# Six middle halves of the second layer written out in a row instead of looped in three pairs

## The chip, the cores and the metric

The kernel runs on one core of a Trainium2 chip. The metric is the device time of one launch in microseconds (us); lower is better. A core has a tensor engine for matrix products (PE; its weight loads, shown as PEld, overlap the products), a vector engine (DVE), a scalar engine (ACT), a general engine (POOL, GpSimd) and an engine that here only issues transfers (SP). Each of the five runs its own instruction stream, and they meet through semaphores. In an instruction stream some instructions are handled by the engine's sequencer alone: waits, register arithmetic and branches. In the profile they carry the queue's name, as in PEldq or DVEq.

## What is computed

Two cross-attention layers on the same activations, batch 8, 512 positions, 640 channels, 20 heads of 32, with a context of 77 tokens of 1024 features. The second layer treats the last 4 tokens as image tokens and adds a similarity term to their logits:

```python
# layer 0
q, k, v = heads(x @ Wq.T), heads(ctx @ Wk.T), heads(ctx @ Wv.T)
x = merge(softmax(q @ k^T * scale) @ v) @ Wo.T + bo + x
# layer 1: text = ctx[:, :73], ip = ctx[:, 73:]
probs_t = softmax(q @ k_t^T * scale);  text_out = probs_t @ v_t
qsem    = l2norm(probs_t @ text);      sem = qsem @ l2norm(ip)^T
probs_ip = softmax(q @ k_ip^T * scale + 0.5 * sem) * mask
x = (text_out + probs_ip @ v_ip) @ W_out + b_out + x
```

(The 77 context tokens leave no image tokens in layer 0.)

## The kernel before

`context_block` first makes the keys, values and Gram matrices of both layers from the context and writes them to DRAM; `attention_block` does the rest. Products that need more than one pass are done as high and low parts (`x_hl`, `q_hl`, `o_hl`, `wq_hl`, `wo_hl`: three passes per product).

`attention_block` is a software pipeline over units n = 0 to 16, each called a half here. Units 0 to 7 are the batches in layer 0 and units 8 to 15 the same batches in layer 1; unit 16 only drains. The function `half(n, par, cur, prev, nxt)`, one version per engine, emits the instructions of one unit in 10 slots: query projection of batch n in slots 0 to 4 (L1279, `a_proj_ps<-x_hl,wq_hl`), output projection of batch n-1 in slots 5 to 9 (L1279, `a_proj_ps<-a_o_hl,wo_hl`), and beside them scores (L1198, `a_s_ps`), transposes of the probabilities (L1221, `a_t_ps`), in layer 1 two Gram products for each transpose (L1237, `a_t_ps` and `a_g_ps`), and the product with the values (L1256, `a_o_ps`). `par` is the parity of n and picks the buffers of two; `cur`, `prev` and `nxt` are the layers of the batches n, n-1 and n+1.

ACT evacuates and exponentiates, DVE does maxima, sums, products (L1084, `a_prod`) and the low parts, POOL scales probabilities (L822), takes the power -0.5 (L830) and the low part of the next x (L814), and SP issues all transfers of this block. The order of the work is written out by hand: the function `schedule` calls `half` in the same way on every engine. It holds two device loops, `engine.Fori`: L673 over the pairs (2, 3) and (4, 5), and L679 over the pairs (9, 10), (11, 12) and (13, 14). Inside a loop n is a register expression, `2 * pair + B + 1`, so semaphore targets such as `10 * m + i + 1` and DRAM addresses such as `keys[layer][g, rows, :, m - B * layer]` are computed with register instructions on the engine that needs them, and each engine ends a pass with its own compare and branch. Units 0, 1, 6, 7, 8, 15 and 16 are written out, with plain numbers. Some waits are emitted only if n is a plain number (`isinstance(m, int)`): the transposes' wait on `ones_set` for m equal to B, and in `load_x` the count of `out_done` that is waited for is `ring_count(m - B, par, k)` with a plain number, 320 without.

Of the kernel before, what the change touches and what calls it, by code (L numbers as in the profile page):

```python
# [31 lines left out]
B, S, C, E_CTX, L = 8, 512, 640, 1024, 77  # L32
# [553 lines left out]
def attention_block(nc, xs, split_weights, bias, keys, values, mask, values_ip, gram, wq_hl, wo_hl, x_hl, stores):  # L586
# [7 lines left out]
    with ExitStack() as ctx:  # L594
# [72 lines left out]
        def schedule(engine, half):  # L667

            half(0, 0, 0, None, 0)
            half(1, 1, 0, 0, 0)
            with engine.Fori(0, (B - 4) // 2) as pair:  # L673
                half(2 * pair + 2, 0, 0, 0, 0)
                half(2 * pair + 3, 1, 0, 0, 0)
            half(B - 2, 0, 0, 0, 0)
            half(B - 1, 1, 0, 0, 1)
            half(B, 0, 1, 0, 1)
            with engine.Fori(0, (B - 2) // 2) as pair:  # L679
                half(2 * pair + B + 1, 1, 1, 1, 1)  # L680
                half(2 * pair + B + 2, 0, 1, 1, 1)
            half(2 * B - 1, 1, 1, 1, None)
            half(2 * B, 0, None, 1, None)

# [169 lines left out]
        def _(sp):  # L854
# [12 lines left out]
            def half(n, par, cur, prev, nxt):  # L867
# [49 lines left out]
                if has_prev:  # L917
                    store_out(sp, n - 1, 1 - par, G - 1, prev)

            schedule(sp, half)  # L920
            for r in range(2):
                sp.wait_ge(out_done[r], 16 * (2 * B * G // 2))

        @block.gpsimd
        def _(pool):
            for zeros in (val, gm):
                nc.gpsimd.memset(zeros[:], 0.0).then_inc(zeroed, 1)
            nc.gpsimd.memset(neg_half[:], -0.5).then_inc(consts, 1)
            nc.gpsimd.memset(pip[:], 0.0).then_inc(consts, 1)
            nc.gpsimd.memset(ident[:], 0.0).then_inc(ident_0, 1)  # L930
            pool.wait_ge(ident_0, 1)
            nc.gpsimd.affine_select(out=ident[:], in_=ident[:], compare_op=ALU.not_equal, fill=1.0, base=0,
                                    pattern=[[-1, P]], channel_multiplier=1).then_inc(consts, 1)

            wait_context_stores(pool)
            nc.gpsimd.memset(e[:, :, NT * GL:E_ROW], 0.0).then_inc(consts, 1)

            def half(n, par, cur, prev, nxt):
                for slot in range(SLOTS):
                    a = (n, par, cur, prev, slot)  # L940
                    if u := norm_unit(*a):
                        ip_logits(pool, *u)
                    if u := s_unit(*a):
                        normalise(pool, *u)
                    if (u := of(*a, lag=6, count=G, stride=2, layers=(0,))) and isinstance(u[0], int) and u[0] == B - 1:


                        pool.wait_ge(t_ready, 10 * u[0] + 2 * u[2] + 2)
                        nc.gpsimd.memset(e_v[u[2]][:, :, :, L_TEXT:L], 1.0).then_inc(ones_set, 1)
                    if slot >= 5 and nxt is not None:  # L950
                        split_x_lo(pool, n + 1, slot - 5, 1 - par)

            schedule(pool, half)

        @block.scalar
        def _(act):
# [67 lines left out]
            def evac_o(m, mp, g, layer):  # L1024
                act.wait_ge(pv_ready, G * m + g + 1)
                nc.scalar.activation(o_hl[mp][:, 0, g, :], o_ps[:], ACT.Copy).then_inc(o_hi, 1)  # L1026

            schedule(act, half)

        @block.vector  # L1030
# [376 lines left out]
```

## Time and profile before

| | us |
|---|---|
| median of 3 runs | 1265.66 |
| lowest and highest | 1264.2 and 1268.33 |
| the profiled execution, its time | 1263.7 |
| its span, first to last instruction | 1261.9 |

| engine | busy us | share of the span |
|---|---|---|
| PE | 1232.8 | 98% |
| PEld | 1029.9 | 82% |
| DVE | 750.5 | 59% |
| ACT | 630.4 | 50% |
| POOL | 445.9 | 35% |

A share of busy time is an average over the stages; where an engine is idle inside a stage is read from the timeline of that engine. Matmul ends are modelled, so the starts of matmul groups are the safer clock. The granted tensor clock is 0.997 over the span. Instructions are themselves fetched from DRAM while the program runs; the profile lists those packets as two queues of kind "instruction", one with packets of 16 KB (q8: 61 packets, 1.00 MB) and one with packets of mostly 8 KB (q14: 62 packets, 0.51 MB).

### The profile page before, as it was taken

What the parts mean: (1) busy time and instruction counts of PE and PEld (TensorE: products, weight loads), DVE (VectorE), ACT (ScalarE), POOL (GpSimd) and SP (SyncE); (2) the same over time, 40 slices, a digit from 0 to 9 for tenths busy, and PEclk for the clock granted to TensorE, in tenths of its full rate; (3) what the DMA queues carried; (4) which work ended last, traced back from release to release, by engine and by line L of the source; (5) the groups of instructions that cost most, each with busy time, mean ns of one, the idle gap of its engine ahead of it and who ended that gap; (6) DMA issues with size and microseconds to landing.
All of it is one profiled execution on the core that took longest, in us unless ns stands there. A gap on an engine that the chain in (4) does not pass through costs nothing.

```text
span 1261.9 us, 23618 instructions
## 1 busy us (share of the span) xinstructions
PE 1232.8 (98%) x7742; PEld 1029.9 (82%) x7742; DVE 750.5 (59%) x1363; ACT 630.4 (50%) x2013; POOL 445.9 (35%) x391
## 2 busy tenths in 40 slices
PE   8999998999999999999999999999999999999987
PEld 8999986877787778777788888878888788888865
DVE  4324367666666666666546666666666666666664
ACT  4323325444444444444565556656565556666541
POOL 1200015233332323233334454544545444354341
PEclk9999999999999999999999999999999999999998
DMA  6788622132231313134424131222313123130121
GB/s 226 238 312 284 258 62 61 49 102 74 85 98 52 101 47 116 46 100 133 136 73 142 44 92 40 69 66 56 92 42 89 28 57 92 43 90 25 52 86 44
DMA packets 105354, 123.08 MB, mean 98 GB/s; under 512 B 43579, under 2 KB 69163, under 8 KB 104975
## 3 DMA queue, kind: packets, MB, share of 16 engines
q1 hardware_dynamic: 101551, 104.80, 27.7%
q0 software_dynamic: 3680, 16.78, 3.8%
q8 instruction: 61, 1.00, 0.3%
q14 instruction: 62, 0.51, 0.1%
HBM read 82.95 MB, written 37.26 MB: 95 GB/s over the span
## 4 chain that ended last, share of the span: by engine, by line
PE 68%; issue 16%; POOL 10%; ACT 2%; DVE 2%; DMA 1%; SPq 1%; POOLq 0%; DVEq 0%; ACTq 0%
PE a_proj_ps L1279 30%; PE a_t_ps L1221 8%; PE a_s_ps L1198 8%; PE ups L495 6%; PE ups L498 6%; POOL a_rnorm L830 5%; PE a_o_ps L1256 5%; POOL x_hl L814 2%; PE a_g_ps L1237 2%; PE a_t_ps L1237 2%; POOL a_e L822 2%; ACT a_e L1012 1%; PE mps L572 1%; PE a_s_ps L1279 1%; POOL a_dot L833 1%
## 5 line engine op out<-in xcount | busy, mean ns | idle before, releaser
L822 POOL TENSOR_TENSOR a_e<-a_e,a_den 128x616 f32<-128x616 f32 (+1 forms) x160 | 191.2, 1195 | 579.3 <-DVE a_den L1072 579.3
L1279 PE MATMUL a_proj_ps<-x_hl,wq_hl 128*128 128x512 f32 x1200 | 304.9, 398 | 1.4 <-PEq L139 1.4
L1279 PE MATMUL a_proj_ps<-a_o_hl,wo_hl 128*128 128x512 f32 x1155 | 293.4, 399 | 1.4 <-DVE a_o_hl L1038 1.4
L1279 PEld LDWEIGHTS a_proj_ps<-x_hl,wq_hl 128*128 128x128 f32 x1200 | 216.8, 188 | 59.3 <-issue 15.1
L1279 PEld LDWEIGHTS a_proj_ps<-a_o_hl,wo_hl 128*128 128x128 f32 x1155 | 209.8, 189 | 55.3 <-issue 14.3
L985 ACT ACTIVATE a_pT<-a_t_ps 96x1024 f32<-96x1024 f32 x160 | 163.4, 1021 | 150.4 <-PE a_t_ps L1221 87.8
L1012 ACT ACTIVATE a_e<-a_s_ps,a_row_max 128x73 f32<-128x73 f32 x640 | 194.2, 337 | 0.0
L1198 PE MATMUL a_s_ps<-a_key_bd,a_q_hl 128*128 128x308 f32 x960 | 174.3, 317 | 4.5 <-issue 2.1
L1221 PEld LDWEIGHTS a_t_ps<-a_ident,a_e 128*96 128x96 f32 x1280 | 141.7, 126 | 41.0 <-issue 30.2
L1221 PE MATMUL a_t_ps<-a_ident,a_e 128*96 128x128 f32 x1280 | 167.4, 274 | 2.1 <-ACT a_pT L985 2.1
L1198 PEld LDWEIGHTS a_s_ps<-a_key_bd,a_q_hl 128*128 128x128 f32 x960 | 139.4, 189 | 13.7 <-issue 8.7
L1012 ACT ACTIVATION_READ_ACCUMULATOR a_e<-a_s_ps,a_row_max 128x1 f32 x640 | 142.8, 223 | 0.0
L830 POOL TENSOR_TENSOR a_rnorm<-a_norm,a_neg_half 128x16 f32<-128x16 f32 x40 | 116.4, 2911 | 56.8 <-DVE a_norm L1095 56.2
L994 ACT ACTIVATE a_e<-a_e 128x616 f32<-128x616 f32 x80 | 57.5, 719 | 131.1 <-DVE a_e L1054 131.1
L1052 DVE TENSOR_REDUCE a_row_max<-a_s_ps 128x8 f32<-128x616 f32 x80 | 63.8, 798 | 79.3 <-PE a_s_ps L1198 79.2
L814 POOL TENSOR_TENSOR x_hl<-a_xraw,x_hl 128x512 fp32r<-128x512 f32 x75 | 96.3, 1284 | 0.0
L1256 PE MATMUL a_o_ps<-a_pT,a_val 96*32 96x512 f32 (+1 forms) x640 | 85.2, 604 | 8.4 <-issue 4.7
L1237 PEld LDWEIGHTS a_t_ps<-a_gm,a_pT 96*128 96x128 f32 x640 | 83.7, 191 | 9.1 <-ACT a_pT L985 2.7
L1237 PEld LDWEIGHTS a_g_ps<-a_gm,a_pT 96*128 96x128 f32 x640 | 83.1, 191 | 6.0 <-DVE a_prod L1084 0.2
L1060 DVE TENSOR_REDUCE a_den<-a_e 128x8 f32<-128x616 f32 x80 | 63.6, 795 | 40.1 <-ACT a_e L994 40.1
L1084 DVE TENSOR_TENSOR a_prod<-a_t_ps,a_e 128x308 f32<-128x308 f32 x80 | 38.3, 479 | 80.8 <-PE a_t_ps L1237 80.6
L1038 DVE TENSOR_TENSOR a_o_hl<-a_o_ps,a_o_hl 128x512 fp32r<-128x512 f32 x80 | 54.9, 686 | 51.9 <-ACT a_o_hl L1026 51.9
(103 smaller groups left out, 1364.4 us busy)
## 6 DMA issues: line engine op xcount, KB each, us to landing
a_res<-xT SPq DMA_DIRECT2D x40, 256.0 KB, 3.0
x1T<-a_outs SPq DMA_DIRECT2D x40, 256.0 KB, 3.2
a_xraw<-x1T SPq DMA_DIRECT2D x40, 256.0 KB, 2.8
a_xraw<-xT SPq DMA_DIRECT2D x35, 256.0 KB, 2.8
a_res<-x1T SPq DMA_DIRECT2D x35, 256.0 KB, 3.0
outT<-a_outs SPq DMA_DIRECT2D x35, 256.0 KB, 3.1
keys<-kst SPq DMA_DIRECT2D x20, 308.0 KB, 3.4
a_key_bd<-keys SPq DMA_DIRECT2D x320, 19.2 KB, 2.2
```

Of the source, the lines that this page charges most:

```text
L495: return nc.tensor.matmul(bank[:, 0:HALF], w[:, a, k, m * P - c0:(m + 1) * P - c0], chl[:, b, k, h * HALF:(h + 1) * HALF], **flags)
L498: return nc.tensor.matmul(bank[0:n, 0:VC], chl[:, b, k, u[1] * P:u[1] * P + n], w[:, a, k, 0:VC], **flags)
L814: nc.gpsimd.tensor_tensor(x_hl[:, 1, k, :], xraw[(par * KC + k) % 2][:], x_hl[:, 0, k, :].bitcast(F32), ALU.subtract).then_inc(x_lo, 1)
L822: nc.gpsimd.tensor_tensor(v, v, r.unsqueeze(3).to_broadcast([P, 2, HG, keys_of(layer)]), ALU.mult).then_inc(prob_done, 1)
L830: nc.gpsimd.tensor_tensor(rnorm[:], norm2[:], neg_half[:], ALU.pow).then_inc(rnorm_done, 1)
L985: nc.scalar.activation(buf[0:WIN, 2 * hp:2 * hp + 2, :], t_ps[0:WIN], ACT.Copy).then_inc(t_copied, 1)
L1012: ex = nc.scalar.activation(e_v[g][:, 2 * tp + b, h, 0:L_TEXT], s_ps[:, b, h * L:h * L + L_TEXT], ACT.Exp, bias=row_max[:, k:k + 1], accum ...
L1198: mm = nc.tensor.matmul(s_ps[:, b, 0:GL], q_hl[:, a, g, t * P:(t + 1) * P], key_bd[:, w, g, :], start=(a == w == 0), stop=(a == 1))
L1221: mm = nc.tensor.transpose(t_ps[0:WIN, hh, t * P:(t + 1) * P], e[:, g, at:at + WIN], ident[:])
L1237: mm = nc.tensor.matmul(g_bank[hh][:, t, :], buf[0:WIN, 2 * hp + hh, t * P:(t + 1) * P], gm[0:WIN, mp, :], start=(t == 0), stop=(t == NT - ...
L1256: mm = nc.tensor.matmul(o_ps[h * D:(h + 1) * D, :], val[0:rows, at:at + D], buf[0:rows, h, :], start=True, stop=True, tile_position=(0, h ...
L1279: mm = nc.tensor.matmul(bank, w[:, a, k, c * P:(c + 1) * P], rhs[:, b, k, :], start=(k == 0 and a == b == 0), stop=(k == k_of - 1 and a == 1))
```

## The change

The loop L679 is replaced by six calls of `half` with plain numbers, n = 9 to 14, on every engine. Nothing else is edited; the loop L673 of the first layer stays.

```diff
             half(B - 2, 0, 0, 0, 0)
             half(B - 1, 1, 0, 0, 1)
             half(B, 0, 1, 0, 1)
-            with engine.Fori(0, (B - 2) // 2) as pair:
-                half(2 * pair + B + 1, 1, 1, 1, 1)
-                half(2 * pair + B + 2, 0, 1, 1, 1)
+            for n in range(B + 1, 2 * B - 1):
+                half(n, (n - B) % 2, 1, 1, 1)
             half(2 * B - 1, 1, 1, 1, None)
             half(2 * B, 0, None, 1, None)
```

In the orders below, `a_o_hl,wo_hl` is the output projection, `x_hl,wq_hl` the query projection, `a_s_ps` the scores, `a_gm` the Gram products; REGISTER_ALU and ISA are register instructions. Line numbers behind the loop are one lower in the changed kernel.

PE at the end of the body of the loop before (end of units 10, 12 and 14), and the rows behind the loop (unit 15):

```order
L1279 MATMUL a_proj_ps<-a_o_hl,wo_hl 128x512 x9
L1237 MATMUL a_t_ps<-a_gm,a_pT 128x96 x4
L1234 REGISTER_ALU
L1237 MATMUL a_g_ps<-a_gm,a_pT 128x96 x4
L1279 MATMUL a_proj_ps<-a_o_hl,wo_hl 128x512 x6
L679 REGISTER_ALU
L679 COMPARE_AND_BRANCH
L1198 MATMUL a_s_ps<-a_key_bd,a_q_hl 128x308 x6
L1221 MATMUL a_t_ps<-a_ident,a_e 96x128 x8
```

PE at the head of that body, to which the branch goes back (the start of units 11 and 13 is the third row on):

```order
L679 UNCONDITIONAL_BRANCH
L679 ISA
L1192 ISA
L1198 MATMUL a_s_ps<-a_key_bd,a_q_hl 128x308 x6
L1207 REGISTER_ALU
L1212 REGISTER_ALU
L1215 ISA
L1221 MATMUL a_t_ps<-a_ident,a_e 96x128 x8
```

PE in the changed kernel from the end of unit 10 into unit 11:

```order
L1278 MATMUL a_proj_ps<-a_o_hl,wo_hl 128x512 x9
L1236 MATMUL a_t_ps<-a_gm,a_pT 128x96 x4
L1236 MATMUL a_g_ps<-a_gm,a_pT 128x96 x4
L1278 MATMUL a_proj_ps<-a_o_hl,wo_hl 128x512 x6
L1197 MATMUL a_s_ps<-a_key_bd,a_q_hl 128x308 x6
L1220 MATMUL a_t_ps<-a_ident,a_e 96x128 x8
L1255 MATMUL a_o_ps<-a_pT,a_val 32x512 x4
L1278 MATMUL a_proj_ps<-x_hl,wq_hl 128x512 x9
```

The matrix products stand in the same order; the branch and the register instructions between them are gone.

DVE at the end of the body before, and in the changed kernel at the same place:

```order
L1079 REGISTER_ALU
L1084 TENSOR_TENSOR a_prod<-a_t_ps,a_e 128x308
L1072 RECIPROCAL a_den<-a_den 128x8
L1176 SCALAR_TENSOR_TENSOR a_outs<-a_proj_ps,a_bias_c,a_res 128x512
L679 REGISTER_ALU
L679 COMPARE_AND_BRANCH
```

```order
L1083 TENSOR_TENSOR a_prod<-a_t_ps,a_e 128x308
L1071 RECIPROCAL a_den<-a_den 128x8
L1175 SCALAR_TENSOR_TENSOR a_outs<-a_proj_ps,a_bias_c,a_res 128x512
L1083 TENSOR_TENSOR a_prod<-a_g_ps,a_e 128x308
L1092 TENSOR_REDUCE a_norm<-a_prod 128x16
```

Here too only the branch and register instructions left; ACT, POOL and SP change in the same way.

## Rows read from the trace of the kernel before

**Rows 1.** The page: busy us (share of the span) xinstructions of each engine.

```profile
PE 1232.8 (98%) x7742; PEld 1029.9 (82%) x7742; DVE 750.5 (59%) x1363; ACT 630.4 (50%) x2013; POOL 445.9 (35%) x391
```

**Rows 2.** Waits of PE, 680.8 to 1140.2: us in total, times, longest.

```profile
PE a_s_ps L1198 <- issue: 2.1, 2, 1.2
PE a_s_ps L1198 <- DVE a_q_hl L1156: 0.6, 2, 0.4
```

**Rows 3.** Timeline of PE (start us, us): first projection of units 9 to 15.

```profile
680.84 2.34 PE L1279 MATMUL a_proj_ps<-x_hl,wq_hl 128*128 128x512 f32 x9
...
756.78 2.33 PE L1279 MATMUL a_proj_ps<-x_hl,wq_hl 128*128 128x512 f32 x9
...
834.16 2.33 PE L1279 MATMUL a_proj_ps<-x_hl,wq_hl 128*128 128x512 f32 x9
...
910.54 2.33 PE L1279 MATMUL a_proj_ps<-x_hl,wq_hl 128*128 128x512 f32 x9
...
987.64 2.33 PE L1279 MATMUL a_proj_ps<-x_hl,wq_hl 128*128 128x512 f32 x9
...
1064.30 2.33 PE L1279 MATMUL a_proj_ps<-x_hl,wq_hl 128*128 128x512 f32 x9
...
1140.20 2.33 PE L1279 MATMUL a_proj_ps<-x_hl,wq_hl 128*128 128x512 f32 x9
```

**Rows 4.** Timeline of PE where units 10, 12, 14 and 15 end.

```profile
831.25 1.11 PE L1198 MATMUL a_s_ps<-a_key_bd,a_q_hl 128*128 128x308 f32 x6 [1.19 <-issue]
...
984.73 1.11 PE L1198 MATMUL a_s_ps<-a_key_bd,a_q_hl 128*128 128x308 f32 x6 [0.92 <-issue]
...
1135.93 1.63 PE L1279 MATMUL a_proj_ps<-a_o_hl,wo_hl 128*128 128x512 f32 x6
...
1211.89 1.62 PE L1279 MATMUL a_proj_ps<-a_o_hl,wo_hl 128*128 128x512 f32 x6
```

**Rows 5.** Line 679: queue, count, ns min/median/max, start; 826 to 833.5.

```profile
L679 PEldq COMPARE_BRANCH  x1: 3710/3710/3710, 827.3 to 827.3; - x1
...
L679 DVEq COMPARE_BRANCH  x1: 67/67/67, 830.2 to 830.2; - x1
...
L679 DVEq FUSED_REGOPS  x1: 105/105/105, 833.2 to 833.2; - x1
```

**Rows 6.** The same, PE's branch at 981 (980 to 987.7) and 1134.8 (1134 to 1142).

```profile
L679 PEldq COMPARE_BRANCH  x1: 3436/3436/3436, 981.0 to 981.0; - x1
...
L679 PEldq COMPARE_BRANCH  x1: 83/83/83, 1134.8 to 1134.8; - x1
```

**Rows 7.** Line 673, the first layer's loop, 374 to 384: PE's branch back.

```profile
L673 PEldq COMPARE_BRANCH  x1: 238/238/238, 375.5 to 375.5; - x1
```

**Rows 8.** Instruction queues (packets, MB, share), 267 to 380, then 382 to 497.

```profile
q8 instruction: 5, 0.08, 0.3%
...
q14 instruction: 1, 0.01, 0.0%
```

**Rows 9.** The same, 827 to 833, then 1140 to 1216.

```profile
q8 instruction: 2, 0.03, 2.3%
...
q8 instruction: 4, 0.07, 0.4%
```

**Rows 10.** Line 1079, register instructions of DVE's queue.

```profile
L1079 DVEq ALU_OP  x87: 40/40/45, 688.3 to 1132.8; - x87
```

**Rows 11.** Busy time by stretch: stretch, length, PE, PEld, DVE, ACT, POOL, clock, DMA.

```profile
756.78:834.16 77.38, 76.19 (x494) 64.00 (x490) 48.74 (x101) 46.12 (x205) 35.58 (x30) 1.00 0.24 67
1064.30:1140.20 75.90, 75.90 (x494) 64.08 (x490) 49.72 (x102) 46.12 (x205) 35.60 (x30) 1.00 0.22 64
```

**Rows 12.** Timeline of PE: first projection of layer-0 units 5, 6 and 7.

```profile
439.55 3.59 PE L1279 MATMUL a_proj_ps<-x_hl,wq_hl 128*128 128x512 f32 x15
...
497.03 3.59 PE L1279 MATMUL a_proj_ps<-x_hl,wq_hl 128*128 128x512 f32 x15
...
554.31 3.59 PE L1279 MATMUL a_proj_ps<-x_hl,wq_hl 128*128 128x512 f32 x15
```

## The prediction, written before the changed kernel had run

> **What bounds the kernel now.** I first read the busy shares: PE is busy for 98% of the span, no other engine for more than 59% [rows 1]. So the end moves only if PE idles less or does less, and the change removes no matrix product. Then I asked for PE's waits in the stretch that the change rewrites, from the first projection of unit 9 to that of unit 15. There are four: two of kind "issue" (no semaphore, the engine had nothing to run), 2.1 us together, and two for DVE's `a_q_hl`, 0.6 us together [rows 2]. Both kinds can hang on the loop, so I laid the units side by side by the start of their first projection. The differences of the seven starts [rows 3] are
>
> unit 9: 75.94; unit 10: 77.38; unit 11: 76.38; unit 12: 77.10; unit 13: 76.66; unit 14: 75.90 us, sum 459.36.
>
> The six do the same work. Units 10 and 12 end a pass of the loop with a branch that is taken; unit 14 ends with the same branch not taken. A length here runs from first projection to first projection, so the few products at the head of the next unit, where the stall is, belong to the unit before.
>
> Next the stall itself. The first matmul behind the branch starts at 831.25 after 1.19 us idle, and at 984.73 after 0.92 us [rows 4]. PE's sequencer reaches the branch at 827.3, ahead of its array, and stays in it for 3.71 us; at 981.0 for 3.44 us; when the branch falls through, 0.08 us [rows 5, 6]. The work it had queued covers some 2.5 us of it and the rest is idle. DVE's branch itself lasts 0.07 us, but its next register instruction starts at 833.2, some 3 us behind the branch at 830.2 [rows 5].
>
> What is waited for shows in the instruction packets. The branch back in the first layer's loop takes PE only 0.24 us [rows 7]: its first pass fetched 5 packets of 16 KB, its second none of them, only one of the other queue [rows 8]. Around the branch at 827.3 in the second layer two such packets arrive within 6 us, where unit 15, in straight code, takes 4 in 76 us [rows 9]. So the second layer's longer body has to be fetched again when the branch is taken, and PE and DVE stand still for it.
>
> The Trainium skill, page "Runtime: NRT & Kernel Launch", section "Instruction fetch mechanics", says that a taken branch whose target is not in the window held on chip forces a fetch of the target before execution goes on; by that rule the two taken branches here would stall, and the trace agrees, with 3.71 and 3.44 us.
>
> **The change part by part.** Removed, branches: the two taken ones. What each costs PE is read from whole units, since the idle time shown leans on modelled ends. Unit 10 against unit 14, the same instructions with the branch falling through: 77.38 - 75.90 = 1.48 us. Unit 12: 77.10 - 75.90 = 1.20 us. Together 2.68 us.
>
> Removed, what follows from the stall. Units 11 and 13 are longer than unit 9 by 76.38 - 75.94 = 0.44 and 76.66 - 75.94 = 0.72 us, and these are the two waits for `a_q_hl` [rows 2, 3]. DVE restarts about 2 us later than PE (833.2 against 831.25) [rows 4, 5], is then behind with the products of slot 0, and delivers the low part of q late. In unit 9, entered without a taken branch, PE does not wait there. Together 1.16 us. Branches and after-effects make 2.68 + 1.16 = 3.84 us, the same as 459.36 less two of 75.94 + 75.90 + 75.94 + 75.90 + 75.94 + 75.90 = 455.52.
>
> Removed, register instructions. DVE alone has 87 of one line, 40 ns each [rows 10], and every engine has such. In a unit without a branch stall PE is busy the whole 75.90 us, DVE only 49.72, ACT 46.12 and POOL 35.60 [rows 11]; a few tenths less on those three end in their own slack of 26 us and more. Whether PE's own register work costs something can be compared directly. Unit 15 is already written out. From its first projection to its last output projection it takes 1211.89 - 1140.20 = 71.69 us; the looped unit 14 takes 1135.93 - 1064.30 = 71.63 us [rows 3, 4]. So: nothing, with -0.06 us as the one end. The other end is from the first layer, where the looped unit 5 takes 57.48 us and the written-out unit 6 57.28 us [rows 12]: 0.20 us for a unit, which for six units would be 1.2 us more gain. I take 0, because the nearer row is of this layer and this code.
>
> Added, instructions as code. The written-out stretch is three times as long in DRAM but executes once, in order. Unit 15 is such code and drew its 4 packets of 16 KB at no loss [rows 9, 4], and unit 9, the loop's first pass, ran through code never seen before in 75.94 us, with no "issue" wait [rows 2, 3]. I put this at 0. If that cover were gone, an exposed fetch would cost what it costs at the branch with its after-effect: 1.48 + 0.44 or 1.20 + 0.72, both 1.92 us.
>
> The same section of that page says that code is streamed in blocks and that crossing a block is mostly hidden. The trace has this at 71.69 against 71.63 us; by the "mostly" alone the sum would stay within the bounds given.
>
> Added, waits. With plain numbers the transposes of batch 8 that fall in unit 9 wait on `ones_set`, and `load_x` waits for smaller counts of `out_done`. The ones were set by POOL in units 7 and 8, one or two units earlier, and the smaller counts are met sooner than the 320 of before. Behind the first stand PE's transposes; both are met long before and I price both at 0. No transfer moves past another: the order on SP's queue is that of before without its register instructions.
>
> After unit 14, units 15 and 16 are unchanged instructions, bound by the same chain; they start 3.84 us earlier and keep that.
>
> **Sum.** The profiled execution took 1263.7 us, 1261.9 of it span. 1263.7 - 3.84 = 1259.9 us. That execution was 2.0 us below the median of the runs shown, 1265.66, so for the median I expect 1265.66 - 3.84 = 1261.8 us.
>
> **The rivals.** *Register work counts as in the first layer.* 0.20 us for each of the six units on top: 1261.8 - 1.2 = 1260.6. For it: rows 12. Against: units 14 and 15 agree to 0.06 us. Chance 0.08.
>
> *Nothing is gained.* The stall seen is there only under the profile, or written-out code has to be fetched at a moment when transfers are dense and pays the same amount spread out: 1265.7. It would need two exposed fetches in six units, 2 x 1.92 = 3.84. Against: units 9 and 15 show none, and PE's only two "issue" waits of the stretch stand at its only two taken branches. Chance 0.13.
>
> The Trainium skill, page "Advanced Engine Details and Errata", section "Control Flow Timing", gives about 108 ns for a compare-and-branch; by it the two branches would be hidden by PE's queued work and the change would be worth nothing. This trace agrees for the branches at 375.5 and 1134.8 (0.24 and 0.08 us) and not for the two that matter (3.71 and 3.44 us).
>
> *Slower.* One mechanism: PE runs out of fetched code once in every written-out unit, because the packets come in order and each unit has a burst of other transfers. Price 1.92 us a unit, 11.5 for six, less the 3.84: 1265.66 + 7.7 = 1273.3. It outweighs the gain from the third unit on that pays. For it: only that fetches do stall PE where they are not early. Against: units 9 and 15 again. Chance 0.04.
>
> **How the numbers follow.** The forecast (3.84 us gone) has 0.72, register work 0.08, nothing 0.13, slower 0.04, and 0.03 is left for what I don't see. The forecast's own range is 1260.0 to 1263.5, since the three runs shown lie 4 us apart and a median of such runs moves by about 1. The overall range reaches down to the second case with its scatter, 1258.8, and up to 1265.2, which takes in half of the third. Faster by over 0.3% means below 1261.9 us, which is about what a measurement of this kernel can tell from no change; the forecast lies right on that edge. I give a little over half of its chance to faster, since its time is just below the edge: 0.72 x 0.6 = 0.43, and with 0.08 from the second case and 0.01 of the rest 0.52. Same has 0.72 x 0.4 + 0.12 + 0.02 = 0.43, slower 0.05.
>
> **What would show it.** In the profile of the changed kernel: no branch of line 679; no "issue" wait of PE between units 9 and 15; no wait for `a_q_hl` there; all six units between 75.8 and 76.0 us; DVE, ACT and POOL each a little earlier inside a unit without PE moving; some four 16 KB instruction packets in each unit. The prediction is wrong if units are shorter than 75.8 (register work did count), if one "issue" wait of 1 us or more stands inside the written-out stretch (fetch exposed), or if units are as forecast and the time did not fall, which would put the loss before 680 or behind 1140.

## The result

The changed kernel is faster by 0.4%: 1259.51 us, median of 7 runs (1258.18 to 1260.63), against 1264.2 us of the kernel before beside it (7 runs, 1263.49 to 1268.33). The ratio is 0.9956, 95% interval 0.9942 to 0.997. A second series, with 29 runs of the kernel before, gave 0.9963 (0.995 to 0.9976): 1259.06 against 1264.43 us.

| profiled execution | before | after |
|---|---|---|
| its time, us | 1263.7 | 1258.79 |
| span, us | 1261.9 | 1257.0 |
| instructions | 23618 | 22028 |
| up to unit 9's first projection, us | 680.84 | 679.14 |
| units 9 to 14, us | 459.36 | 455.76 |
| from unit 15's first projection to the end, us | 121.7 | 122.1 |

PE's timeline at the first projections of units 9 to 15 in the changed kernel (start us, us, engine, line); it answers to rows 3:

```profile
679.14 2.34 PE L1278 MATMUL a_proj_ps<-x_hl,wq_hl 128*128 128x512 f32 x9
...
755.11 2.33 PE L1278 MATMUL a_proj_ps<-x_hl,wq_hl 128*128 128x512 f32 x9
...
831.05 2.33 PE L1278 MATMUL a_proj_ps<-x_hl,wq_hl 128*128 128x512 f32 x9
...
907.01 2.33 PE L1278 MATMUL a_proj_ps<-x_hl,wq_hl 128*128 128x512 f32 x9
...
982.95 2.33 PE L1278 MATMUL a_proj_ps<-x_hl,wq_hl 128*128 128x512 f32 x9
...
1058.91 2.33 PE L1278 MATMUL a_proj_ps<-x_hl,wq_hl 128*128 128x512 f32 x9
...
1134.90 2.33 PE L1278 MATMUL a_proj_ps<-x_hl,wq_hl 128*128 128x512 f32 x9
```

The six lengths are 75.97, 75.94, 75.96, 75.94, 75.96 and 75.99 us, where before they went from 75.90 to 77.38. The four waits of rows 2 are gone: the list of PE's waits in this stretch is empty. The busy time by stretch (stretch, length, PE, PEld, DVE, ACT, POOL, granted clock, DMA) of the changed kernel answers to rows 11:

```profile
679.14:1134.90 455.76, 455.41 (x2944) 384.45 (x2940) 296.41 (x600) 276.72 (x1230) 213.20 (x180) 1.00 0.24 67
1134.90:1257.00 122.10, 110.78 (x681) 90.53 (x677) 69.89 (x145) 53.44 (x230) 41.14 (x35) 0.97 0.17 51
```

PE is busy for all but 0.35 us of the six units. So the stretch gave 459.36 - 455.76 = 3.60 us. The spans differ by 4.9: 1.70 us more were gained ahead of unit 9, in code that is the same, and 0.4 lost in the drain. The experiments ask which of this belongs to the change.

The instruction packets of the stretch, before (680.84 to 1140.2) and then after (679.14 to 1134.9):

```profile
q8 instruction: 28, 0.46, 0.4%
q14 instruction: 43, 0.35, 0.2%
```

```profile
q8 instruction: 24, 0.39, 0.4%
q14 instruction: 22, 0.18, 0.1%
```

The written-out code, three times as long in DRAM, fetches less than the loop did. The loop fetched its body again in every pass; that some of it came for nothing is the likely reason for the rest, and isn't shown.

### The profile page after: what moved, and what is told of

The parts are those of the page before. It is cut to its first block, busy times and chain, and to the rows that moved or that the text cites. A ratio compares the mean times of both kernels' runs of the same rounds, so it can differ in the third digit from the quotient of the medians.

```text
span 1257.0 us, 22028 instructions
## 1 busy us (share of the span) xinstructions
PE 1230.8 (98%) x7742; PEld 1029.4 (82%) x7742; DVE 749.6 (60%) x1363; ACT 630.6 (50%) x2013; POOL 446.0 (35%) x391
## 4 chain that ended last, share of the span: by engine, by line
PE 94%; ACT 1%; DVE 1%; DMA 1%; issue 1%; POOL 1%; SPq 1%; DVEq 0%; POOLq 0%; ACTq 0%
PE a_proj_ps L1278 42%; PE a_t_ps L1220 11%; PE a_s_ps L1197 11%; PE a_o_ps L1255 6%; PE ups L498 6%; PE ups L495 6%; PE a_g_ps L1236 5%; PE a_t_ps L1236 5%; PE mps L572 1%; PE a_s_ps L1278 1%; ACT a_e L1011 1%; ACT a_pT L984 0%; DMA a_pT<-a_pipT 0%; PE a_t_ps L1278 0%; DMA craw<-ctxT 0%
```

## The experiments

**Both kernels once more.** No edit. In the first traces 1.4 us of the difference lay ahead of the first layer's loop.

> The kernel before, unchanged, to see how it differs from itself. All theories: ratio 1.000 within 0.1 to 0.2%. Its trace is what tells them apart: in the first trace of this kernel the first query projection behind the first layer's unit 1 started at 267.15 us, in the changed kernel's at 265.72. Theory A (the 1.4 us ahead of the loops are scatter of the first transfers from run to run): here that start lies anywhere between 265.5 and 267.5, and units 10 to 13 take 77.4, 76.4, 77.1 and 76.7 us again (stretch of six units 459.4 +- 0.3). Rival B (the changed kernel starts faster for a reason of its own): 267.1 +- 0.2.

> The changed kernel, unchanged. Theory A: the stretch of six units takes 455.8 us again, 3.6 less than before, and that is all that is systematic; its start behind unit 1 scatters between 265.5 and 267.5; the ratio by 5 rounds is 0.9965 to 0.997. Rival B (something outside of the stretch gains too): start 265.7 +- 0.2 again, ratio 0.9955 to 0.9962.

Measured: the kernel before against itself 1.0003 (0.9995 to 1.0012); the changed kernel 0.9963. The stretch of six units:

```profile
679.01:1138.38 459.37, 456.44 (x2944) 384.39 (x2940) 297.52 (x600) 276.86 (x1230) 213.20 (x180) 1.00 0.23 66
1138.38:1260.20 121.82, 110.51 (x681) 90.25 (x677) 69.88 (x145) 53.44 (x230) 41.14 (x35) 0.97 0.17 53
```

```profile
679.77:1135.56 455.79, 455.36 (x2944) 384.44 (x2941) 296.39 (x600) 277.08 (x1230) 213.18 (x180) 1.00 0.23 66
1135.56:1257.60 122.04, 110.83 (x681) 90.51 (x677) 69.91 (x145) 53.52 (x230) 41.15 (x35) 0.97 0.17 53
```

The first fence is the kernel before, the second the changed one. The stretch as a whole repeats to 0.03 us: 459.37 and 455.79. For the kernel before that is in part luck, since its units don't repeat so well: units 10 to 13 take 77.59, 76.42, 77.46 and 76.06 us here and 77.38, 76.38, 77.10 and 76.66 in the first trace. Unit 9 starts at 679.01 in this trace of the kernel before and at 679.77 in this one of the changed kernel, the other way round than in the first pair. What lies ahead of the loop is scatter of the start; theory A holds there. But the two series give 4.7 and 5.4 us where the stretch has 3.6 (3.6 us is a ratio of 0.9972; the interval of the first series ends at 0.997, that of the second takes it in). The ratios, 0.9956 and 0.9963, lie below the 0.9965 to 0.997 that theory A gave. So some 1 us is missing from the account, though one series alone doesn't tell it from noise.

**One engine at a time.** Which engine's stall costs it? Three kernels write the six units out on some engines and keep the loop on the others (here for PE alone):

```diff
-        def schedule(engine, half):
+        def schedule(engine, half, straight=False):
...
-            with engine.Fori(0, (B - 2) // 2) as pair:
-                half(2 * pair + B + 1, 1, 1, 1, 1)
-                half(2 * pair + B + 2, 0, 1, 1, 1)
+            if straight:
+                for n in range(B + 1, 2 * B - 1):
+                    half(n, (n - B) % 2, 1, 1, 1)
+            else:
+                with engine.Fori(0, (B - 2) // 2) as pair:
+                    half(2 * pair + B + 1, 1, 1, 1, 1)
+                    half(2 * pair + B + 2, 0, 1, 1, 1)
...
-            schedule(pe, half)
+            schedule(pe, half, True)
```

PE alone written out:

> Six units written out on the tensor engine alone; DVE, ACT, POOL and SP keep the loop. Theory 1 (each engine's own refetch stalls it; PE pays 1.2 to 1.5 us for its own and 0.4 to 0.7 us for DVE's): PE has no issue wait, but DVE restarts some 3 us behind its branch, and PE then waits for its q_lo or its products: units 10 and 12 near 76 to 76.5, units 11 and 13 76.4 to 77; gain 1.5 to 2.7 us of the 3.6. Rival 2 (only PE's stall matters, DVE's lateness is a follow-up of PE's): all units 75.9 to 76.0, gain 3.6 us, ratio as after_again.

Measured: nothing gained, 1265.68 us, ratio 1.0011 (1.0001 to 1.0022), stretch 459.91 us. PE's "issue" waits are gone, and in their place it waits for DVE (timeline of PE):

```profile
839.89 1.10 PE L1202 MATMUL a_s_ps<-a_key_bd,a_q_hl 128*128 128x308 f32 x6 [1.12 <-DVE a_q_hl L1160]
...
994.10 1.12 PE L1202 MATMUL a_s_ps<-a_key_bd,a_q_hl 128*128 128x308 f32 x6 [1.12 <-DVE a_q_hl L1160]
```

Units 11 and 13 take 77.83 and 78.04 us, the other four 75.97 to 76.08. DVE's branch is at 829.0 and its next register instruction at 831.9, as in rows 5. Theory 1 named the wait and missed its size; rival 2 falls.

PE alone in the loop:

> The loop kept on the tensor engine alone; DVE, ACT, POOL and SP written out. Theory 1: PE's branch takes 3.4 to 3.7 us again and idles it 0.9 to 1.2 us, units 10 and 12 are 77.1 to 77.4 us, but with DVE on time units 11 and 13 are 75.9: gain 1.1 us. Rival 2: units 11 and 13 stay 76.4 to 76.7, gain about 0.

Measured: 1262.31 us, ratio 0.9987 (0.9977 to 0.9996), stretch 457.67 us, so 1.7 us gained where theory 1 had 1.1. PE stands still behind its branches (timeline of PE; then the branch in PE's queue):

```profile
830.30 1.11 PE L1202 MATMUL a_s_ps<-a_key_bd,a_q_hl 128*128 128x308 f32 x6 [0.84 <-issue]
...
983.23 1.11 PE L1202 MATMUL a_s_ps<-a_key_bd,a_q_hl 128*128 128x308 f32 x6 [0.86 <-issue]
```

```profile
L683 PEldq COMPARE_BRANCH  x1: 3355/3355/3355, 826.7 to 826.7; - x1
```

Units 10 and 12 take 77.01 and 77.02, units 11 and 13 75.91 and 75.92: with DVE on time the after-effect is gone.

DVE alone in the loop (`schedule(dve, half)`, the others with True):

> The loop kept on DVE alone; PE, ACT, POOL and SP written out. In pe_straight (all but PE looped) PE waited 1.12 us for DVE's low part of q at each taken branch and units 11 and 13 took 77.8 and 78.0 us. Theory 1 (that was DVE's own refetch): the same here, units 11 and 13 77.8 to 78.0, nothing gained over the kernel before in the stretch (459.7 to 459.9). Rival (ACT's and SP's refetch took part): 11 and 13 at 76 to 77.

Measured: 1264.35 us, ratio 0.9999 (0.999 to 1.0009), stretch 459.75 us, units 11 and 13 77.88 and 77.61, with these waits (timeline of PE):

```profile
839.50 1.11 PE L1202 MATMUL a_s_ps<-a_key_bd,a_q_hl 128*128 128x308 f32 x6 [1.03 <-DVE a_q_hl L1160]
...
993.19 1.12 PE L1202 MATMUL a_s_ps<-a_key_bd,a_q_hl 128*128 128x308 f32 x6 [1.02 <-DVE a_q_hl L1160]
```

The two units are 1.9 and 1.6 us longer than in the changed kernel, which is more than these two waits; with modelled ends of matmuls the trace doesn't show where the rest goes. ACT, POOL and SP looped as well, in the first of these kernels, add only 0.16 us. Theory 1 holds.

Set out in a table, what the stretch loses against the 455.8 us of the changed kernel:

| in the loop | stretch, us | lost, us |
|---|---|---|
| none | 455.76 and 455.79 | |
| PE | 457.67 | 1.9 |
| DVE | 459.75 | 4.0 |
| all but PE | 459.91 | 4.1 |
| all | 459.36 and 459.37 | 3.6 |

The losses don't add: 1.9 and 4.0 would be 5.9, and all engines together lose 3.6. The likely reason is that both engines fetch at the same time, so that DVE's delay counts only as far as it outlasts PE's; it was not tested further.

**How long may a body be?** The first layer's branch back costs PE 0.24 us, the second layer's 3.4 to 3.9. Its body on PE is 2103 instructions (988 matmuls and 980 weight loads in the trace, 135 others in the program; the counts here are good to about ten), that of the first layer about 1400. Three kernels, one run of each, keep the loop and leave work out of PE's body; inside the loop:

```diff
-                    for a, w in PASSES:
+                    for a, w in passes():
...
-                    for a, b in PASSES:
+                    for a, b in passes():
```

where `passes()` is `(PASSES[0], PASSES[2])` in the first of them and `PASSES[:1]` in the other two. The last also has `for t in range(NT // 2)` in the Gram products.

> The kernel before with its loop of the second layer, where inside that loop PE leaves out the second of three passes in projections and scores, so the loop's body on PE is shorter by 140 of its 988 matmuls and as many weight loads: 1823 instructions instead of 2103. Theory 1 (the branch stalls because PE's body doesn't fit what it holds; the first layer's 1398 do): PE's branch back takes about 0.24 us instead of 3.4 to 3.9, few or no 16 KB packets arrive in passes two and three; DVE, whose body is as before, still restarts 3 us behind its branch. Rival (the taken branch costs 3.4 us in this stage whatever the length): 3.4 us again.

> As short_body, but inside the second layer's loop PE does one of the three passes in projections and scores; the body on PE is 1551 instructions (708 matmuls, as many weight loads, 135 others). Short_body's 1823 still stalled 4.0 us at its branch, the first layer's some 1400 don't. Theory 1 (length decides, the limit lies in between): 0.24 us or 3.5 to 4 us, either places the limit. Rival (in this stage every taken branch of PE stalls, whatever the length): 3.5 to 4 us here and in one_pass_gram.

> As one_pass, and half of the Gram products in the loop are left out too: 1231 instructions, fewer than the first layer's body. Theory 1: PE's branch takes 0.24 us and passes two and three fetch no 16 KB packets. Rival (the stage, not the length): 3.5 to 4 us.

Measured: 1267.54, 1275.32 and 1293.43 us (why less work takes longer stands at the end). The line of the loop in PE's queue, in the order of these three kernels:

```profile
L681 PEldq COMPARE_BRANCH  x1: 3978/3978/3978, 828.8 to 828.8; - x1
```

```profile
L681 PEldq COMPARE_BRANCH  x1: 233/233/233, 831.8 to 831.8; - x1
```

```profile
L681 PEldq COMPARE_BRANCH  x1: 226/226/226, 833.3 to 833.3; - x1
```

At 1823 instructions the branch still stalls, so the 0.24 us expected there was wrong; at 1551 and 1231 it doesn't, in the same stage and beside the same transfers. So length decides, and the rival of the stage falls. PE waits more in the shorter bodies, but a body that is merely fetched in time would still draw its packets, and these stop too: 16 KB packets in the first, second and third pass are 8, 10 and 10 before, 8, 11 and 7 with 1823 instructions, 6, 1 and 0 with 1551, and 5, 0 and 0 with 1231. PE's limit here lies between 1551 and 1823 instructions. DVE's branch, with an unchanged body of 415 instructions, is followed by 2.8 to 3.7 us without a register instruction in all three (for the second: 835.3 to 838.1).

The Trainium skill, page "Runtime: NRT & Kernel Launch", section "Instruction fetch mechanics", gives PE room for 2048 instructions and speaks of a window of two pages for the target of a branch. Measured here: 1823 instructions stall already, and 1551, which is more than six blocks of 256, don't. So the code that PE can branch back over here without a new fetch is longer than two blocks and shorter than the room. The measurement decides.

**Where the missing microsecond is.** The runs list their granted clocks. The kernel before ran at a mean clock of 0.997 in 14 of the 29 runs beside the second series (mean 1263.35 us) and at 0.992 to 0.996 in 15 (mean 1265.2 us); the changed kernel at 0.997 in 10 of its 12 runs (mean about 1259.1). The traces show where the lower clock falls: the granted clock is 1.00 in the whole stretch and 0.97 or 0.94 from unit 15's first projection on, where PE waits in the drain. At 0.97 this last part takes 121.7 to 122.1 us (the four traces above), at 0.94 123.1 to 123.7 (three traces below). So a new theory, C: the change also moves the drain to a place where it meets the lower clock less often. To test it, the drain was moved back with the loop still written out, by repeated matmuls whose result is overwritten:

```diff
                         query_bank(n, slot, has_prev)
+                        if isinstance(n, int) and n == 6 and slot == 2:
+                            for _ in range(8):
+                                nc.tensor.matmul(bank, wq_hl[:, 0, 0, slot * P:(slot + 1) * P], x_hl[:, 0, 0, :], start=True, stop=True)
                         project(bank, wq_hl, x_hl, slot, range(1))
```

> The changed kernel with 8 more matmuls on the tensor engine in unit 6 (the first product of its third query projection issued 9 times; the last one counts), 8 x 0.23 = 1.8 us. It moves units 7 to 16 later by 1.8 us and leaves the loop written out. Theory C (besides the 3.6 us of the stretch, the change moves the drain of units 15 and 16 to a place in time where less of it falls to the lower of the two clocks; what counts is where the drain lies): between the two, a share of executions at a mean clock of 0.994 to 0.996 instead of 0.997, time 1261.1 to 1262.0. Rival D (the written-out loop itself keeps the clock): all at 0.997, 1259.2 + 1.8 = 1261.0.

> The same with 16 more matmuls, 3.7 us: the drain lies where the kernel before has it, with the loop still written out. Theory C: about half of the executions at 0.994 to 0.996, as before, and the time of before, 1264.2 +- 0.4, ratio 0.9995 to 1.000. Rival D: all at 0.997, 1259.2 + 3.7 = 1262.9, ratio 0.999. In both the stretch of units 9 to 14 takes 455.8 us.

Measured: 8 more matmuls, 1262.52 us, ratio 0.9993 (0.9983 to 1.0003), 10 of 11 runs below a clock of 0.997. 16 more, 1263.82 us, ratio 1.0001 (0.9992 to 1.001), 5 of 11 below. Drain of both, busy time by stretch as above:

```profile
681.16:1137.02 455.86, 455.41 (x2945) 384.45 (x2941) 296.51 (x600) 277.10 (x1230) 213.61 (x180) 1.00 0.24 66
1137.02:1260.10 123.08, 112.98 (x681) 91.49 (x677) 70.04 (x145) 53.53 (x230) 41.21 (x35) 0.94 0.17 52
```

```profile
682.80:1138.66 455.86, 455.53 (x2945) 384.49 (x2941) 296.42 (x600) 276.67 (x1230) 213.17 (x180) 1.00 0.23 66
1138.66:1262.00 123.34, 112.89 (x681) 91.31 (x677) 70.02 (x145) 53.44 (x230) 41.13 (x35) 0.94 0.17 52
```

The stretch is the same 455.86 in both. With 8 matmuls, 1.8 us, the time rose by some 3.2 us (1262.5 against 1259.3), to more than the 1261.1 to 1262.0 of theory C: the clock fell in nearly all executions. With 16, 3.6 us in the trace, it rose by 4.5 and equals that of the kernel before. Rival D, the written-out loop keeps the clock, falls: the loop is written out in both, and 15 of 22 runs have the lower mean clock.

Theory C isn't shown by this. It gave the 8 matmuls a share between those of the two kernels, and theirs is above both (that of the kernel before is 8 of 23 runs in this series). Nor does the place of the drain settle the clock of an execution: it starts at 1138.38 us at 0.97 in the second trace of the kernel before and at 1138.66 at 0.94 with 16 matmuls; the next experiment has a pair 0.01 us apart. And the changed kernel itself ran only in the first two series, not beside these runs. What decides whether an execution meets the lower clock for longer stays open.

Whatever decides it, the shares account for part of the missing 1 us: 15 of 29 runs with the lower clock before, 2 of 12 after, and 1265.2 - 1263.35 = 1.85 us between the two kinds, so (0.52 - 0.17) x 1.85 = 0.65 us. With so few runs the difference of the shares can be chance: over all series the kernel before has the lower clock in 39 of 80 runs, between 8 of 23 and 8 of 11 by set. Compared at 0.997 alone, before and after are 4.2 us apart (1263.35 against 1259.1), which leaves about 0.6 us over the 3.6 of the traces. What that is stays open; two traces of each kernel don't show it. The branch's time in PE's queue differs from trace to trace (3.44 and 3.71 us in one of the kernel before, 3.80 and 3.93 in the other), and longer stalls in other runs could hold it, but that wasn't measured.

**No loop at all.** The first layer's loop written out as well:

```diff
-            with engine.Fori(0, (B - 4) // 2) as pair:
-                half(2 * pair + 2, 0, 0, 0, 0)
-                half(2 * pair + 3, 1, 0, 0, 0)
+            for n in range(2, B - 2):
+                half(n, n % 2, 0, 0, 0)
```

> The first layer's loop (units 2 to 5) written out too, so no loop is left. Its branch back is not waited for (0.24 us in PE's sequencer, ahead of its array), so only register work can be gained. Theory R (the 57.48 against 57.28 us of looped and written-out units is the register instructions on the way q -> q_lo -> scores): units 2 to 5 take 57.28 each, 0.8 us less in all, ratio 0.9956 to 0.9963. Rival S (0.20 us comes from something else in units 6 and 7): 57.48 again, time as the changed kernel.

Measured: 1259.79 us, ratio 0.9971 (0.996 to 0.9982). Busy time by stretch: units 2 to 5, units 9 to 14, the rest:

```profile
266.39:495.55 229.16, 229.16 (x1323) 180.43 (x1322) 143.26 (x220) 104.08 (x141) 73.67 (x60) 1.00 0.26 80
679.09:1134.91 455.82, 455.36 (x2944) 384.44 (x2940) 296.63 (x600) 277.14 (x1230) 213.56 (x180) 1.00 0.23 66
1134.91:1258.60 123.69, 113.71 (x681) 92.29 (x677) 69.94 (x145) 53.51 (x230) 41.22 (x35) 0.94 0.17 52
```

Units 2 to 5 take 57.29 us each instead of 57.48, as theory R had it: 0.75 us less in all. But the ratio is above the 0.9956 to 0.9963 that was expected: the time did not fall. 5 of 7 runs had a clock below 0.997, and the drain of this trace took 123.69 us, so the gain was given back at least in part there; the two runs at 0.997 (1259.62 and 1258.83) don't show it either, and they are too few to say. The drain starts at 1134.91 here, where the changed kernel's first trace has 1134.90, and yet at 0.94 and not at 0.97. This version doesn't beat the changed kernel.

## Why the prediction missed

The direction was right, and the mechanism in the main: two branches that stall, gone with the loop. The forecast time, 1261.8 us, was 2.3 us above the measured one, more than half of the fall of 3.84 us that it forecast. The measured time lies below the forecast's own range, 1260.0 to 1263.5, and inside the overall one. Of the 2.3 us, 1.46 come from the base (1265.66 against 1264.2) and 0.85 from the fall (4.69 against 3.84). Those 0.85 are a balance: the stretch gave 0.24 less, and about 1.1 us were gained outside of it, which the sum put at nothing. By its steps:

- *What bounds the kernel, and the two branches that stall PE by fetching again.* Held. There is no branch, no "issue" wait and no wait for `a_q_hl` in the stretch, and the shortened bodies show that it is length that makes the branch expensive.
- *The sum of the stretch, 3.84 us.* Mis-sized by little: 3.60 us, twice, because a unit came to 75.96 us instead of 75.92. Register work was put at 0 between -0.06 and +0.20 us a unit; it measured -0.04 (a written-out unit is 0.04 us longer than 75.92), near the end that the row of this layer gave.
- *Its split into 2.68 us for PE's branches and 1.16 for what follows on DVE.* Wrong as causes. DVE's stall alone costs 4.0 us and PE's alone 1.9. By the split, the change on PE alone would have gained 2.68 us; the run of it gained nothing. That the sum still came out near 3.60 is no merit of the split: all engines were changed at once, and the lengths of whole units hold whatever both stalls cost together.
- *Written-out code at no cost.* Held: six units with a spread of 0.05 us, and 24 packets of 16 KB, four a unit as forecast.
- *"They start 3.84 us earlier and keep that", of units 15 and 16.* This step failed. The drain doesn't have one length: it takes 121.7 to 122.1 us at a mean clock of 0.97 and 123.1 to 123.7 at 0.94, and the lower clock was met in 2 of 12 runs of the changed kernel and in 15 of 29 of the kernel before. That accounts for about 0.65 of the 1.1 us outside of the stretch. Why the shares differ, and what the other 0.4 to 0.6 us are, stays open.
- *The base.* The median of three runs, 1265.66 us, was taken as it stood. This step failed too, and it is the largest part of the miss: over 7, 29, 23 and 17 runs the median was 1264.2, 1264.43, 1263.88 and 1264.16. From 1264.2 the same fall of 3.84 us gives 1260.4, inside the forecast's own range and 0.85 us from the measured time.
- *The rivals.* "Nothing" (0.13) and "slower" (0.04) did not come. The one on register work (0.08) named a time, 1260.6, nearer to the measured one. That was luck, as its cause did not act in this layer; in the first layer it did, with 0.19 us a unit.

## What to carry to other kernels

Look at the branch of a device loop in each engine's own queue: a back edge that takes microseconds, and a gap behind it on another engine, say that the body is fetched again. Such stalls on several engines need not add up (1.9 and 4.0 us alone, 3.6 together here), so taking one away may gain nothing; write the loop out on all, or shorten the body on all. And where an engine's clock falls in a drain, a few microseconds gained ahead of it can come out as more or as less, so judge a small gain by many runs and by the lengths of single stretches.

## What the runs showed of the hardware

- A taken branch of PE takes 0.22 to 0.24 us with a body of 1231 to 1551 instructions and 3.4 to 4.0 us with 1823 or more. On DVE, the branch itself takes 0.07 us, and where the body has 415 instructions it is followed by about 3 us without a register instruction.
- Less work can take longer. With one of three passes in the loop, PE has 2108 matmuls instead of 2944 in units 9 to 14 and takes 473.05 us instead of 459.37; with half of the Gram products gone as well, 1628 and 489.26 us. The granted clock is 0.88 and 0.79 there, against 1.00 in both full kernels. Busy time by stretch of these two:

```profile
680.04:1153.09 473.05, 364.53 (x2108) 261.42 (x2105) 294.21 (x603) 271.90 (x1230) 212.98 (x181) 0.88 0.23 63
```

```profile
679.06:1168.32 489.26, 338.62 (x1628) 224.88 (x1624) 292.71 (x603) 272.32 (x1230) 214.24 (x182) 0.79 0.22 62
```

PE is idle for 109 and 151 us of them. In the first it then waits for other engines, most of all for ACT (us in total, times, longest):

```profile
PE a_s_ps L1206 <- ACT a_e L1016: 67.3, 52, 2.2
```

The clock falls to its lower level, 1.2 GHz, for part of the time. How the longer time divides between the waits and the clock wasn't measured.
